# First attention: two VectorE steps of a batch issued on GpSimd instead

**Profiler page.** The page is one execution under the profiler, slowest core; times in us unless marked ns, Lnnn a source line. Parts: engine busy times, 40 slices in busy tenths (PEclk is TensorE's granted clock), DMA queues, the critical chain, the costliest instruction groups (busy, mean ns, idle before and its releaser), DMA issues.

```text
span 1026.5 us, 21438 instructions
## 1 busy us (share of the span) xinstructions
PE 925.9 (90%) x6695; PEld 727.9 (71%) x6695; DVE 742.9 (72%) x2630; ACT 649.2 (63%) x1877; POOL 479.0 (47%) x718
## 2 busy tenths in 40 slices
PE   3888999899997788989989999888999999999998
PEld 3767777677776567678856666775677777669987
DVE  4789999999999976455522322578877777876885
ACT  2778989898888752312213433336777777787874
POOL 2367777877776843237500020446151011027994
PEclk9799999999999899999989999989999999999999
DMA  8998987998789820612122231455644453104550
GB/s 190 223 197 171 207 195 183 181 192 210 156 188 181 298 78 0 255 38 104 67 92 94 88 128 62 101 97 132 155 73 72 64 137 59 33 29 149 185 185 32
DMA packets 106190, 135.53 MB, mean 132 GB/s; under 512 B 10272, under 2 KB 79840, under 8 KB 105952
## 3 DMA queue, kind: packets, MB, share of 16 engines
q1 hardware_dynamic: 96848, 119.88, 49.1%
q0 software_dynamic: 3072, 8.39, 2.8%
q10 hardware_dynamic: 6160, 5.90, 1.6%
HBM read 79.87 MB, written 16.52 MB: 94 GB/s over the span
## 4 chain that ended last, share of the span: by engine, by line
PE 45%; POOL 8%; DVE 4%; issue 2%; DMA 1%; ACT 1%; DVEq 0%; POOLq 0%; ACTq 0%
PE d_scores L901 7%; PE d_scores L1642 7%; PE d_scores L805 6%; PE d_scores L1632 4%; PE d_turned L817 4%; PE d_summed L1585 4%; PE d_turned L917 3%; PE d_turned L1655 3%; POOL r_each_down L729 2%; POOL p_own L1539 2%; POOL p_wide L1539 2%; PE d_scores L1585 1%; DMA r_each_down<-r_answers,r_spot_i 1%; PE d_scores L909 1%; PE d_summed L1592 1%
## 5 line engine op out<-in xcount | busy, mean ns | idle before, releaser
L415 ACT ACTIVATE d_Z<-d_Z,d_small 128x256 f32<-128x256 f32 x512 | 253.5, 498 | 46.8 <-DVE d_small L501 46.1
L501 DVE CUSTOM_DVE_ANT_0 d_Z<-d_scores,d_bias 128x256 f32<-128x256 f32 x512 | 190.8, 409 | 5.9 <-PE d_scores L318 5.9
L241 POOL TENSOR_SCALAR d_second<-d_Z,d_small,minus_lambda 128x256 f32<-128x256 f32 x256 | 142.2, 565 | 32.9 <-PE d_turned L330 21.4
L328 PE MATMUL d_turned<-ident,d_Z 128*128 128x128 f32 x512 | 129.3, 292 | 0.0
L1837 ACT ACTIVATE p_Z<-p_Z,p_small 128x256 f32<-128x256 f32 x256 | 114.9, 500 | 21.5 <-DVE p_small L2000 20.6
L330 PE MATMUL d_turned<-ident,d_second 128*128 128x128 f32 x512 | 122.4, 278 | 0.0
L2000 DVE CUSTOM_DVE_ANT_0 p_Z<-d_scores,p_bias 128x256 f32<-128x256 f32 x256 | 97.1, 417 | 11.0 <-PE d_scores L1632 11.0
L318 PE MATMUL d_scores<-d_k_st,d_q_st 48*128 48x256 f32 x512 | 66.0, 338 | 42.9 <-DVE d_small L501 33.3
L805 PE MATMUL d_scores<-r_xT,r_Wup 128*128 128x512 f32 x384 | 92.7, 397 | 4.8 <-DVE r_xT L1067 4.8
L415 ACT ACTIVATION_READ_ACCUMULATOR d_Z<-d_Z,d_small 128x1 f32 x512 | 96.6, 189 | 0.0
L1642 PE MATMUL d_scores<-ident,p_Z 128*128 128x128 f32 x512 | 84.8, 289 | 10.2 <-issue 8.0
(11 more groups left out here) (274 smaller groups left out, 2088.0 us busy)
## 6 DMA issues: line engine op xcount, KB each, us to landing
d_bias<-in_mask_full SPq DMA_DIRECT2D x64, 512.0 KB, 6.5
d_k_st<-d_k_src SPq DMA_DIRECT2D x96, 128.0 KB, 5.7
d_q_st<-d_q_src SPq DMA_DIRECT2D x96, 128.0 KB, 6.9
p_own_raw<-in_L_ffn_w SPq DMA_DIRECT2D x10, 1024.0 KB, 7.3
p_wide<-p_k_src SPq DMA_DIRECT2D x48, 128.0 KB, 4.4
p_wide<-p_q_src SPq DMA_DIRECT2D x48, 128.0 KB, 4.3
p_PT<-in_L_ffn_w SPq DMA_DIRECT2D x6, 1024.0 KB, 6.2
r_slots<-r_zeros SPq DMA_DIRECT2D x1, 4992.0 KB, 18.9
```

The costliest lines, as they stand in the source:

```text
L241: last = nc.gpsimd.tensor_scalar(second[:, v % 2, q, :], Z[:, v % 4, 1, q, :], coef[:, v % 4, q:q + 1], mem["minus_lambda"][:, v % H:v % H ...
L328: nc.tensor.matmul(out, Z[:, u % 4, 0, q, k * P:(k + 1) * P], ident[:], is_transpose=True, start=True, stop=False)
L415: last = nc.scalar.activation(Z[:, u % 4, m, q, :], Z[:, u % 4, m, q, :], ACT.Exp, bias=negmax[:, u % 4, m, q:q + 1], scale=-1.0, accum_ou ...
L501: nc.vector.tensor_tensor_reduce(Z[:, u % 4, m, q, :], psS[u % 2][m][:, q * S:(q + 1) * S], bias[:, u % MASKS, q, :], -1.0, FLT_MAX, ALU.a ...
```

**Starting point.**

| what | before |
|---|---|
| time, median of 3 runs | 1027.48 us (1024.89 to 1028.51) |
| the profiled execution's own time | 1028.41 us |
| its span in the trace | 1026.5 us |
| VectorE busy over the span | 742.9 us, 72% |
| GpSimd busy over the span | 479.0 us, 47% |
| TensorE matmuls busy over the span | 925.9 us, 90% |
| granted TensorE clock over the span | 0.97 |

**Computes.**

```python
def _layernorm(x, axis=-1, eps=1e-05):
    m = jnp.mean(x, axis=axis, keepdims=True)
    v = jnp.var(x, axis=axis, keepdims=True)
    return (x - m) / jnp.sqrt(v + eps)

def _L0_xattn_ref(query, key, value, attn_mask, ...):   # 16 heads of 16
    ...
    lam = jnp.exp(jnp.sum(lambda_q1 * lambda_k1, -1)) - jnp.exp(jnp.sum(lambda_q2 * lambda_k2, -1)) + LAMBDA_INIT
    s1 = jnp.einsum('bhqd,bhkd->bhqk', q1, k1) * SCALE + attn_mask
    s2 = jnp.einsum('bhqd,bhkd->bhqk', q2, k2) * SCALE + attn_mask
    attn = jax.nn.softmax(s1, axis=-1) - lam * jax.nn.softmax(s2, axis=-1)
    out = jnp.einsum('bhqk,bhkd->bhqd', attn, v)
    rms = jnp.sqrt(jnp.mean(out * out, axis=-1, keepdims=True) + EPS)
    out = out / rms * rms_scale
    out = out * (1.0 - LAMBDA_INIT)
    out = out.transpose(0, 2, 1, 3).reshape(b, s, H * DH)
    return out @ W_o

x = x + jnp.tanh(g_xattn[0]) * _L0_xattn_ref(_layernorm(x, axis=-1), ctx_1024, ctx_1024, ...)
```

**Modification.** Two steps leave VectorE's loop and enter GpSimd's. The rows of batch b+1 are normalised by GpSimd at the end of its unit i = 1 (VectorE did it at i = 0); VectorE keeps only those of batch 0, ahead of the loop. The heads are multiplied by their root by GpSimd in the unit in which it makes the second half of that root, i = 0 and 8 (VectorE did it at i = 1 and 9). The work, its operands and the buffers stay as they were.

```diff
     def gpsimd(pool, beside):
 ...
+        def normalise(b):
+            pool.wait_ge(rstd_ready, b + 1)
+            pool.wait_ge(filled, FILLED["xT", b - 1])
+            for q in range(ST):
+                last = nc.gpsimd.tensor_scalar(xn[:, q, :], X[:, 2 * b + q, :], mv[:, q, 0:1], rstd[:, q:q + 1],
+                                               ALU.subtract, ALU.mult)
+            last.then_inc(xn_ready, 1)
 ...
             for q in range(ST):
                 for n in norms(u, 2 + q):
 ...
+            for n in norms(u, 3):
+                heads = slice(n % 2 * HALF, n % 2 * HALF + HALF)
+                pool.wait_ge(rms_ready, 2 * n + 2)
+                if n > 1:
+                    pool.wait_ge(filled, FILLED["oT", n // 2 - 1])
+                nc.gpsimd.tensor_tensor(ON[:, :, heads, :], O[:, :, heads, :],
+                                        rms[:, :, heads].unsqueeze(3).to_broadcast([P, ST, HALF, DH]), ALU.mult)\
+                    .then_inc(on_ready, 1)
+            if i == 1 and b + 1 < B:
+                normalise(b + 1)
             if i == 10 and b + 2 < B:
                 split_ctx(b + 2)
 ...
     def vector(dve, beside):
 ...
-            if i == 0 and b + 1 < B:
-                normalise(b + 1)
             if i == 10 and b + 2 < B:
                 moments(b + 2)
 ...
-            for n in norms(u, 4):
-                heads = slice(n % 2 * HALF, n % 2 * HALF + HALF)
-                dve.wait_ge(rms_ready, 2 * n + 2)
-                if n > 1:
-                    dve.wait_ge(filled, FILLED["oT", n // 2 - 1])
-                nc.vector.tensor_tensor(ON[:, :, heads, :], O[:, :, heads, :],
-                                        rms[:, :, heads].unsqueeze(3).to_broadcast([P, ST, HALF, DH]), ALU.mult)\
-                    .then_inc(on_ready, 1)
```

More of the change, by code:

```diff
@@ L443, in moments, with normalise_first @@
             last.then_inc(stats_ready, 1)
[L445 to L448, removed]
+        def normalise_first():
+            dve.wait_ge(rstd_ready, 1)
             for q in range(ST):
-                last = nc.vector.tensor_scalar(xn[:, q, :], X[:, 2 * b + q, :], mv[:, q, 0:1], rstd[:, q:q + 1],
+                last = nc.vector.tensor_scalar(xn[:, q, :], X[:, q, :], mv[:, q, 0:1], rstd[:, q:q + 1],
                                                ALU.subtract, ALU.mult)
@@ L483, in vector @@
         lower("k")
-        normalise(0)
+        normalise_first()
         lower("q")
```

**Outcome.** The edit cost 1.9% of the run time.

The changed kernel is slower: 1046.04 us (median of 4 runs, 1045.36 to 1049.17) against 1027.99 us, a ratio of 1.0186 with a 95% interval of 1.0154 to 1.0217. That is about 19 us by the ratio and 18 between the two medians: ratios here are taken over the runs and not from two medians, and differ a little from theirs. The prediction was 1026 us in a range of 1018 to 1034.

A forecast was written before the change was run, and what follows sets the result against it. The prediction took VectorE as the bound: of 2.2 us a batch removable, TensorE's stall gives back all but about 0.2 us, 1.5 us over 7 batches, hence 1026 us, in a range of 1018 to 1034.

The forecast's parts named there:

- VectorE bounds the units before the change: Units of the first attention: VectorE is the bound, busy 39.10 of 40 us, so work leaving it shortens the time.
- The heads and their wait, with the rows: Two head products, their wait for GpSimd's root and two normalisations leave VectorE: 2.2 us a batch, at most 16 us.
- One head product with its wait: The product at unit 9 with its wait for GpSimd's root: the saving that stays, 0.7 us a batch.
- GpSimd's place is bad: Around units 15, 0 and 1 GpSimd runs without pause; rows ready at 164.4, so TensorE stands some 3 us per batch.
- The stall is set against the 3.5 us in 40 that TensorE has free: TensorE's stall gives back all saved at units 0 and 1 and about 0.5 us more, leaving about 0.2 us a batch.
- The other side, slower: TensorE does not catch up, its list dense through units 3 to 5: 0.8 us a batch, 1033 us; slower given 0.28.

**Why the prediction was wrong.**

The main cause of the 19 us is that GpSimd hands over the normalised rows too late. TensorE takes its list in order and stood for them 3.7 us in each of 7 batches, 26.2 us together, and then ran the next units at a lower clock. With the rows put back on VectorE and the heads left on GpSimd the kernel took 1014.69 us, about 10 us less than before; with all of the moved work on GpSimd but the rows normalised three units earlier, 1025.36 us; with the change as it was made and idle work for TensorE in its wait, 1032.01 us.

What each part costs is read from the time between two successive batches' turned rows on TensorE:

| kernel | us a batch |
|---|---|
| before | 41.64 |
| heads alone on GpSimd | 40.28 |
| the change, with idle work in TensorE's wait | 42.96 |
| the change, rows as two products | 44.40 |
| the change | 44.54 |

So the heads give 1.4 us a batch, the wait itself, with whatever else the rows cost on GpSimd, takes 2.7 (40.28 to 42.96), and the lower clock behind it 1.6 (42.96 to 44.54): 2.9 us a batch, 20 us over 7. By ratios to the kernel before, times 1027.6 us, the same sum is -10 us (0.9901), +15.5 us (to 1.0052) and +14 us (to 1.0186). There the clock's part is larger because the idle work kept the clock up at other places too: from 40 to 80 us it was at 1.00 with that work, and at 0.94 before the change.

Point by point:

- *VectorE bounds the units before the change*: right. It was busy 39.10 of 40 us, and relieving it of the heads alone gained about 10 us.
- *The heads and their wait, with the rows, are worth 2.2 us a batch, at most 16 us*: about right where it could be seen. One head product with its wait was put at 0.7 us, so two at about 1.5; the heads alone gave 1.4 us a batch. What the rows would give on VectorE never came to be seen.
- *GpSimd's place is bad; TensorE will stand some 3 us for the rows in each batch*: right in kind, and 3.7 us in size. This step mis-sized one term, the normalisation: 565 ns was borrowed from the scaling of the second softmax, which multiplies twice. The rows subtract and multiply, and took 1227 ns, so the two of a batch came 1.3 us later than reckoned; as two products on the same operands they took 557 ns, and TensorE stood 2.5 us. The Trainium skill's page "GPSIMD Engine Reference", section "Elementwise — side-by-side cycle accounting", has a GpSimd addition of two tensors of 2048 elements at 1.96 times VectorE's time. The rows here measured otherwise: the head product took 620 ns against 418, 1.5 times, and the normalisation 1227 against 405, 3.0 times.
- *The stall is set against the 3.5 us in 40 that TensorE has free, and gives back only what units 0 and 1 save, and 0.5 us, 2.0 us a batch*: this step failed, and it is the main one. Even with the normalisation at the length that was assumed, the kernel took 1039.19 us, outside the range. First, the price of the work behind the wait was taken as fixed, so that the clock stood in the sum at nothing. The granted clock fell from 1.00 to 0.63 over the 4.6 us behind one wait, a transpose went from 0.27 to 0.42 us, and this cost 1.6 us a batch. The Trainium skill's page "TensorE: Matmul & The Clock Gate", section "HAM oscillation — how this bites in real kernels", tells of the same pattern, a wait in every round and slower matmuls behind each, with a DMA as what is waited for. The trace agrees, with GpSimd in the DMA's place. Second, the free time was that of the kernel before. It was 3.5 us in 40 there, 1.95 with the heads alone and 0.6 with the idle work in the wait, so only the fall from 1.95 to 0.6, about 1.3 us, paid for a wait of 4.1 us, and 2.7 us a batch were lost. The prediction's own terms give 1.3 for this (2.0 less the 0.7 that the rows were to save). The longer normalisation, 1.3 us a batch, would make up the difference; that is an estimate, as no run has the short one with the clock held up.
- *The other side, slower, was priced at 0.8 us a batch, 1033 us, because TensorE's list is dense behind the stall*: the direction that came, at less than a third of its size, since it had neither the longer operation nor the clock. TensorE was indeed dense with the idle work in its wait, busy 39.4 of 40 us.

**What to carry to other kernels.**

When work moves to an engine with room, look at where in that engine's list it lands and who takes its result in order: the same work three units earlier on the same engine was about 21 us cheaper. Count a stall of TensorE twice, once as the wait and once as the slower matmuls behind it: here 2.7 and 1.6 us a batch. Set it against idle time only as far as the changed kernel still has it; of 3.5 us in 40 before, the faster kernel with the heads alone had 1.95 left. Take an operation's price from a row with the same arithmetic, not only the same shape.

**What the runs showed of the hardware.**

GpSimd's tensor-by-scalars instruction on 128x256 took 1227 ns as subtract and multiply and 557 ns as two multiplications, with the same operands; VectorE took 405 ns for the former. And a shorter wait of TensorE was not followed by a shorter slow stretch: in the batches shown, 2.7 us without work was followed by 6.1 us at a granted clock of 0.50, and 4.1 us by 4.6 us at 0.63. Over the six stretches of 40 us from 80 to 320 us the clock was 0.95 on average with the longer waits and 0.92 with the shorter; one of the six differed, with 0.91 under the longer waits against 0.96 in the other five. What sets that length was not tried.
